# State space layers with column-tiled narrow projections, a block-diagonal B and C product, and one normaliser per layer

### What does this kernel compute?

```python
zxbcdt = u @ in_w.T                      # 128 -> 256 z, 256 x, 16 B, 16 C, 8 dt
z = zxbcdt[..., :DIN]
xBC = zxbcdt[..., DIN:DIN + CONV_DIM]
dt2 = zxbcdt[..., DIN + CONV_DIM:]
dt_fw = softplus(dt2[..., :NH] + dt_bias); dt_bw = softplus(flip(dt2[..., NH:], 1) + dt_bias)
xBC = silu(causal_conv(xBC, conv_w, conv_b))
xs, Bm, Cm = xBC[..., :DIN], xBC[..., DIN:DIN + DST], xBC[..., DIN + DST:]
y_fw = scan(x4, dt_fw, A, Bm, Cm)        # h = exp(dt A) h + dt x B^T ; y = h C
y_bw = flip(scan(flip(x4), dt_bw, A, flip(Bm), flip(Cm)))
y = shift_right(y_fw) + shift_left(y_bw)
y = y + xs * repeat(xs @ fcD_w.T + D, HD)
yz = y * silu(z)
y = yz * rsqrt(mean(yz ** 2, -1) + 1e-05) * norm_w
return y @ out_w.T
```

### What was edited?

The 8 columns of dt are projected by four matmuls of 512 tokens onto the four 32-column tiles of TensorE's output partitions, copied, and turned back by four transposes, in place of 16 matmuls with `u` as weights. B and C (32 rows) are projected in the same way, so that their convolution and SiLU work on 128x512 and not on 32x2048, straight from PSUM. B and C are written to DRAM and read back into `bexp` and `cexp`, one block of 16 rows for each sequence of a group, by 16 DMAs per layer with 64-byte runs; one matmul per group then gives the 16 (18 with the shifts) columns that mask and reduce gave. The skip sums use column tiles as well. Transposes are kept in 8 copies of 512 columns, not in 16 of 256. The x projections come ahead of the z projections, and `z` gets its SiLU as it leaves PSUM. The reciprocal is done once per layer on 128x512, after all chunks, with each chunk's sum of squares on a tile of 32 partitions, and spread to 128 partitions by a matmul with a selector; `pp` has four buffers, not two. The next layer waits for one chunk of `u` at a time. The stage ahead loads 6 more small tensors.

```diff
@@ sync, in each layer
-                        sp.dma_start(dram_c, bc[DST:2 * DST, :]).then_inc(c_out, 16)
-                        sp.wait_ge(c_out, layer * 16 + 16)
-                        sp.dma_start(cpad[:, 1:TOK + 1], dram_c).then_inc(c_in, 16)
+                        for c in range(CH):
+                            sp.dma_start(dram_bc[:, c * CW:(c + 1) * CW], bc[32 * c:32 * c + 32, :]).then_inc(bc_out, 16)
+                        sp.wait_ge(bc_out, layer * 16 * CH + 16 * CH)
+                        rows = dram_bc.rearrange("n (g r t) -> r n g t", r=GRP, t=SEQ)
+                        for r in range(GRP):
+                            of = slice(DST * r, DST * r + DST)
+                            sp.dma_start(bexp[of, :, SEQ * r:SEQ * r + SEQ], rows[r, 0:DST],
+                                         allow_slow_non_contiguous=True).then_inc(bc_in, 16)
+                            sp.dma_start(cexp[of, :, 1:SEQ + 1], rows[r, DST:2 * DST],
+                                         allow_slow_non_contiguous=True).then_inc(bc_in, 16)
@@ tensor
-                        for g in range(NG):
-                            ins = pe.matmul(ps[:, 4, g * 8:(g + 1) * 8], u[:, g * P:(g + 1) * P], w_in[:, 544:552],
-                                            start=True, stop=True)
-                        ins.then_inc(proj_dt, 1)
+                        for c in range(CH):
+                            pe.wait_ge(u_done, layer * CH + c + 1)
+                            ins = pe.matmul(ps[32 * c:32 * c + 32, 1, :], w_in[:, 520:552], u[:, c * CW:(c + 1) * CW],
+                                            start=True, stop=True)
+                        ins.then_inc(proj_dt, 1)
+                        for c in range(CH):
+                            ins = pe.matmul(ps[32 * c:32 * c + 32, 0, :], w_in[:, 512:544], u[:, c * CW:(c + 1) * CW],
+                                            start=True, stop=True)
+                        ins.then_inc(proj_bc, 1)
...
-                            for d in range(2):
-                                ins = pe.matmul(ps[:, b, d * P:(d + 1) * P], bc[0:DST, g * P:(g + 1) * P],
-                                                cpad[:, g * P + 2 * d:g * P + 2 * d + P], start=True, stop=True)
-                            ins.then_inc(g_done, 1)
-                            for k in range(2):
-                                ins = pe.transpose(ps[:, 2 + b, k * P:(k + 1) * P], cv[:, k, g * P:(g + 1) * P], ident[:, :])
-                            ins.then_inc(xt_done, 1)
-                            for k in range(2):
-                                ins = pe.matmul(ps[:, 5, g * NHD:(g + 1) * NHD], cv[:, k, g * P:(g + 1) * P],
-                                                fcd[:, k, :], start=(k == 0), stop=(k == 1))
+                        pe.wait_ge(bc_in, layer * 256 + 256)
+                        for g in range(NG):
+                            ins = pe.matmul(ps[:, 2, g * (SEQ + 2):(g + 1) * (SEQ + 2)], bexp[:, g, :], cexp[:, g, :],
+                                            start=True, stop=True)
+                        ins.then_inc(g_done, 1)
+
+                        pe.wait_ge(silu_done, layer * 3 + 2)
+                        pe.wait_ge(projd, layer * UNITS + UNITS)
+                        for c in range(CH):
+                            turn_cv(pe, layer, 0, c)
+                        skip_sums(pe, 0)
...
+                        pe.wait_ge(rs_ready, layer + 1)
+                        for c in range(CH):
+                            pe.matmul(ps[:, BANK + c, :], sel[32 * c:32 * c + 32, :], rs[32 * c:32 * c + 32, :],
+                                      start=True, stop=True).then_inc(spread, 1)
@@ vector
-                            link(dve.tensor_tensor(v, ps[:, b, 0:2 * P].rearrange("p (d r t) -> p d r t", d=2, t=SEQ),
-                                                   bmask[:, :].unsqueeze(1).unsqueeze(3).broadcast_to([P, 2, GRP, SEQ]), ALU.mult))
-                            dve.tensor_reduce(gc[:, g, :, :], v.rearrange("p d r t -> p d t r"), AX, ALU.add).then_inc(g_used, 1)
...
-                            if c >= 1:
-                                gate_and_norm(dve, link, layer, c - 1)
-                        gate_and_norm(dve, link, layer, CH - 1)
+                            if c >= 1:
+                                gate_rows(dve, layer, c - 1)
+                        gate_rows(dve, layer, CH - 1)
+                        dve.wait_ge(rs_done, layer + 1)
+                        link(dve.reciprocal(rs[:, :], rs[:, :]))
+                        dve.sem_inc(rs_ready, 1)
+                        dve.wait_ge(o_kept, layer * CH + CH)
+                        for c in range(CH):
+                            dve.wait_ge(spread, layer * CH + c + 1)
+                            dve.tensor_tensor(u[:, c * CW:(c + 1) * CW], pre[:, 0, c * CW:(c + 1) * CW], ps[:, BANK + c, :],
+                                              ALU.mult).then_inc(u_done, 1)
```

More of the change, by code:

```diff
@@ new lines, in project, with turn_cv @@
+                def project(pe, layer, n):
+                    if n >= 4:
+                        pe.wait_ge(projd, layer * UNITS + n - 3)
+                    c, c0 = n % CH, COLS[n // CH]
+                    pe.matmul(ps[:, BANK + n % 4, :], w_in[:, c0:c0 + P], u[:, c * CW:(c + 1) * CW],
+                              start=True, stop=True).then_inc(proj, 1)
+                def turn_cv(pe, layer, k, c):
+                    if k == 1:
+                        pe.wait_ge(xt_used, layer * 2 * CH + c + 1)
+                    for j in range(4):
+                        g = 4 * c + j
+                        ins = pe.transpose(ps[:, BANK + c, j * P:(j + 1) * P], cv[:, k, g * P:(g + 1) * P], ident[:, :])
+                    ins.then_inc(xt_done, 1)
@@ new lines, in skip_sums, with products @@
+                def skip_sums(pe, k):
+                    for c in range(CH):
+                        ins = pe.matmul(ps[32 * c:32 * c + 32, 3, :], fcd[:, k, :], cv[:, k, c * CW:(c + 1) * CW],
+                                        start=(k == 0), stop=(k == 1))
+                    return ins
+                def products(pe, layer, c):
+                    for g in range(4 * c, 4 * c + 4):
+                        pe.wait_ge(p_ready, layer * NG + g + 1)
+                        if c >= 2:
+                            pe.wait_ge(y_used, layer * 2 * CH + 2 * (c - 1))
+                        for h in range(NHD):
+                            lo = HD * (h % 2)
+                            ins = pe.matmul(ps[lo:lo + HD, BANK + 2 * (c % 2) + h // 2, (g % 4) * P:(g % 4 + 1) * P],
+                                            xtok[:, g, h * HD:(h + 1) * HD], pp[:, g % 4, h, :],
+                                            start=True, stop=True)
+                        ins.then_inc(y_done, 1)
@@ L387, in _ @@
+                        skip_sums(pe, 0)
+                        pe.wait_ge(silu_done, layer * 3 + 3)
+                        skip_sums(pe, 1).then_inc(skip_sum, 1)
+                        turn_cv(pe, layer, 1, 0)
+                        pe.wait_ge(skip_kept, layer + 1)
+                        for j in range(4):
+                            ins = pe.transpose(ps[:, 3, j * P:(j + 1) * P], skp[:, j * P:(j + 1) * P], ident[:, :])
                         ins.then_inc(skip_done, 1)
-                        pe.wait_ge(xt_used, layer * NG + NG)
@@ L390, in _ @@
-                        pe.wait_ge(g_used, layer * NG + NG)
+                        for c in range(1, CH):
+                            turn_cv(pe, layer, 1, c)
+                        pe.wait_ge(xt_used, layer * 2 * CH + 2 * CH)
                         for c in range(CH):
[L392 to L399, removed]
-                                                    start=True, stop=True)
-                                ins.then_inc(y_done, 1)
+                            products(pe, layer, c)
@@ L409, in _ @@
                     with act.Fori(0, 2) as layer:
[L410 to L417, removed]
@@ new lines, in keep_turned, with square @@
+                        def keep_turned(k, c):
+                            act.wait_ge(xt_done, layer * 2 * CH + CH * k + c + 1)
+                            act.copy(xtok[:, 4 * c:4 * c + 4, k * P:(k + 1) * P],
+                                     ps[:, BANK + c, :].rearrange("p (j n) -> p j n", j=4)).then_inc(xt_used, 1)
+                        def square(c):
+                            act.wait_ge(y_used, layer * 2 * CH + 2 * c + 2)
+                            if c >= 2:
+                                act.wait_ge(ssq_done, layer * CH + c - 1)
+                            act.activation(sq[:, c % 2, :, :], cv[:, :, c * CW:(c + 1) * CW], ACT.Square).then_inc(sq_done, 1)
@@ L423, in _, with keep_out @@
+                        def keep_out(c):
+                            act.wait_ge(o_done, layer * CH + c + 1)
```

(121 more changed lines are left out.)

167 lines of the change are left out of this document (71 added, 96 removed).

### What did one profiled run look like?

One profiled execution on the slowest core, in us unless ns is written; L12 is line 12 of the kernel. 1 busy time (PEld: TensorE's weight loads), 2 busy tenths in 40 slices (PEclk: granted clock), 3 DMA queues, 4 the chain that ended last, 5 costly groups with the idle time before them and its releaser, 6 DMA issues. The chain is left out here.

```text
span 3784.4 us, 106734 instructions
## 1 busy us (share of the span) xinstructions
PE 3154.1 (83%) x43205; PEld 2143.6 (57%) x43282; DVE 2080.5 (55%) x4831; ACT 1561.5 (41%) x3966; POOL 284.9 (8%) x990
## 2 busy tenths in 40 slices
PE   7555679666599999999598999999999999997698
PEld 4434255333376766666254677767666777674344
DVE  2756667677555555555221555555555555555454
ACT  2212245455322222222211566666666666663433
POOL 1000110000000000000100000000000000001232
PEclk9575889878799999999799999999999999999899
DMA  2000020200100000000101333333333333330100
GB/s 102 3 0 3 6 50 10 92 0 0 47 1 0 0 0 0 0 0 0 56 20 36 87 91 91 90 89 89 91 91 92 91 92 89 89 91 27 69 33 39
DMA packets 278662, 175.64 MB, mean 46 GB/s; under 512 B 14470, under 2 KB 267990, under 8 KB 278540
## 3 DMA queue, kind: packets, MB, share of 16 engines
q1 hardware_dynamic: 275852, 171.68, 15.4%
q0 software_dynamic: 2752, 3.18, 0.5%
HBM read 164.09 MB, written 13.90 MB: 47 GB/s over the span
## 5 line engine op out<-in xcount | busy, mean ns | idle before, releaser
L1845 PE MATMUL ps<-de_hg,st_at 128*32 128x128 f32 x16384 | 516.2, 275 | 0.3 <-DVE st_at L2007 0.3
L1845 PEld LDWEIGHTS ps<-de_hg,st_at 128*32 128x32 f32 x16384 | 424.4, 110 | 31.6 <-DVE st_at L2007 0.5
L1910 ACT ACTIVATE st_th<-ps,st_sw 128x128 f32<-128x128 f32 x1024 | 291.9, 368 | 237.2 <-PE ps L1817 237.2
L1990 DVE TENSOR_TENSOR st_th<-ps,st_sw 128x512 f32<-128x512 f32 x256 | 177.0, 692 | 163.3 <-PE ps L1817 163.3
L1257 PEld LDWEIGHTS ps<-sa_xt,w_wq 128*128 128x128 f32 x2048 | 234.1, 193 | 11.0 <-issue 9.2
L1257 PE MATMUL ps<-sa_xt,w_wq 128*128 128x128 f32 x2048 | 237.3, 277 | 1.9 <-ACT sa_xt L1373 1.9
L1328 PE MATMUL ps<-sa_wo,sa_ct 128*128 128x512 f32 x512 | 226.4, 600 | 13.2 <-issue 13.2
L1806 PE MATMUL ps<-st_hk,st_cwt 112*32 112x128 f32 x4096 | 164.7, 278 | 82.4 <-DMA st_hk<-padded_alignments 79.1
L1817 PE MATMUL ps<-st_fs,st_waf 32*128 32x128 f32 x4096 | 186.5, 296 | 16.1
L2268 PE MATMUL ps<-rf_wb,rf_sp 128*128 128x512 bf16 x737 | 175.4, 385 | 16.9 <-DVEq L2399 15.3
L1806 PEld LDWEIGHTS ps<-st_hk,st_cwt 112*32 112x32 f32 x4096 | 100.2, 109 | 147.5 <-ACT st_gt L1929 93.6
(11 more groups left out here) (384 smaller groups left out, 5911.8 us busy)
## 6 DMA issues: line engine op xcount, KB each, us to landing
st_hk<-padded_alignments SPq DMA_DIRECT2D x254, 448.0 KB, 3.6
X<-in_x_dram SPq DMA_DIRECT2D x16, 512.0 KB, 9.0
out_dram<-X SPq DMA_DIRECT2D x16, 512.0 KB, 2.7
w_wq<-in_Wq_perm_dram SPq DMA_DIRECT2D x1, 4096.0 KB
sa_wo<-in_Wo_perm_dram SPq DMA_DIRECT2D x1, 4096.0 KB, 14.4
gate_inputs<-dp_ro SPq DMA_DIRECT2D x16, 256.0 KB, 2.3
st_rin<-gate_inputs SPq DMA_DIRECT2D x128, 32.0 KB, 3.3
rf_wf<-in_weightT_dram SPq DMA_DIRECT2D x8, 512.0 KB, 8.1
```

The source lines that it names most:

```text
L1845: ins = pe.matmul(R[g][32 * q:32 * q + 32, :], at[g][:, b, :], hg[:, BG * g + b, q * P:(q + 1) * P], start=False, stop=(b == BG - 1), tile ...
L1910: ins = act.activation(th[g][:, b, :], sums(g, 0)[:, b // 2, (b % 2) * P:(b % 2 + 1) * P], ACT.Tanh, bias=sw[g][:, b:b + 1])
L1990: dve.tensor_tensor(th[g][:, 4:8, :].rearrange("p (k s) n -> p k s n", s=2), sums(g, 1).rearrange("p k (s n) -> p k s n", s=2), sw[g][:, 4 ...
```

### How long did it take before?

| what | value |
|---|---|
| time, median of 3 runs | 3789.64 us (3786.74 to 3790.00) |
| profiled execution: its time, its span | 3786.36 us, 3784.4 us |
| busy share of the span: TensorE, VectorE, ScalarE | 83%, 55%, 41% |
| first state space layer, first matmul to last write of `u` | 64.51 to 238.54 us |
| second layer ends | 412.62 us |
| granted TensorE clock over the whole span | 0.929 |

### What happened to the run time?

The edit saved 4.7% of the run time.

The changed kernel takes 3611.32 us (median of 4 runs, 3607.76 to 3612.49), the kernel before 3789.82 us in the same comparison: a ratio of 0.9529, with a 95% interval from 0.9512 to 0.9545, or 178.5 us less. The profiled execution spans 3610.2 us at a granted clock of 0.949.

What follows compares the result with a forecast made beforehand. The prediction held that no engine bounds a layer, only a TensorE-VectorE ladder. Terms of 83 us plus 6 for waits gave 89 instead of 174 per layer; with 3 per layer for loads, it forecast 3626 us, range 3604 to 3656.

Steps and rivals of the forecast that it cites:

- start term: Start of each layer: about 9 us until the narrow convolution can begin.
- allowance of 6 us: Added to each layer's 83 us sum for steps that wait on TensorE at a low clock.
- No engine bounds a layer; it is a ladder between TensorE and VectorE: Both layers before the change, 174 us each: TensorE and VectorE wait on each other, in rounds of 46 us.
- VectorE should become the engine that sets a layer: Both layers after the change: VectorE sets the time, about 89 us per layer in place of 174.
- rest of softplus and masks: In each layer, softplus and its masks were given 10 us.
- wide convolutions: In each layer, the two wide convolutions stay as they were, at 26 us.
- combining: In each layer, the combining step was given 8.5 us.
- spreading and gating: In each layer's chunks, spreading and gating were given 16 us.
- tail with one reciprocal: End of each layer: 9 us, with the reciprocal paid once instead of four times.
- the loads of B and C from DRAM: 16 short-run DMAs per layer, issues ending 36 to 54 us in, TensorE needing them at 47; 3 us added.
- The strongest way to a slower kernel: Short runs do not overlap, 16 loads take over 110 us per layer, time near 3800 us; slower: chance 0.02.

### Why was the prediction right?

The prediction was 3626 us, in a range from 3604 to 3656; the time is 3611.3. The direction, the place and the engine were right, and the saving came out 15 us larger than forecast. Per layer that is 7 us: a start term 5 us too large and 3 us for loads that never reached the path, less 1 us of small misses. The chunks and the tail took 7 us more than their terms, and an allowance of 6 us, made for another reason, covered most of that, which is luck.

**The main cause.** The kernel before did not run out of an engine; VectorE stood idle for 68.4 of the 174.0 us of a layer. The kernel after leaves it 17.3 us of idle time and takes 38 us of work from it (105.6 to 67.6 us): 51 and 38 make the 89 us that a layer lost. Of the 38 us, 16 are the mask and reduce of the rounds, 10 three of four reciprocals, and 8 the narrow convolution. That it is the waits, and not only the smaller amount of work, was shown both ways. With TensorE's product of B and C, half of its turned blocks and the skip sums merely held back until the wide convolutions were over, no instruction more or less, the two layers took 192.3 us in place of 169.4. With the reciprocal put back into every chunk they took 204.2; of these 34.8 us more, 20 are the reciprocals' own time and the rest waits. In the kernel before, moving one exponential ahead of twelve copies gave 17.3 us, the block-diagonal product alone 28.9 and the single reciprocal alone 27.4. These three sum to 73.6 of 178.7 us. The rest lies in the other parts (the narrow convolution on 512 columns, x ahead of z, turned blocks under the second convolution, four product buffers) and in what the parts do together; no run shows how it is shared out.

**"No engine bounds a layer; it is a ladder between TensorE and VectorE": right, with a correction.** In the stretch of the rounds it was one engine. With the mask and reduce taken away from VectorE, TensorE still took 1.17 us per round at half clock (a granted clock of 0.50), and VectorE waited 15.0 us for its end. What removed that was putting the work under the convolutions: with it held back behind them again, the kernel after lost 11.4 us per layer.

**"VectorE should become the engine that sets a layer": right.** It is busy 67.6 of 84.9 us; the two wide convolutions, 25.6 us, run without a wait.

**The sum by terms.** I had 83 us for a layer, 6 for waits on TensorE and 3 for the loads, 92 in all; the layer took 84.9.

| term | predicted, us | measured, us |
|---|---|---|
| until the narrow convolution begins | 9 | 4.0 |
| narrow convolution | 4 | 4.7, and 0.6 of softplus between |
| rest of softplus and masks | 10 | 9.3 |
| wide convolutions | 26 | 25.6 |
| combining | 8.5 | 8.7 |
| spreading and gating | 16 | 20.0, with 5.3 of waits on TensorE |
| tail with one reciprocal | 9 | 12.1, with 6.3 of waits |
| further waits on TensorE | 6 | in the rows above |
| the loads | 3 | 0 |

*The term that was mis-sized most: "about 9 us until the narrow convolution can begin".* It took 4.0. The 9 us came without a working, so what in them was too large stays open. What the trace shows is that the eight matmuls onto 32-column tiles ran side by side: their 16 passes of 512 columns took 3.95 us at a granted clock of 0.50, 0.25 us each, where a full-width pass of 512 columns in the kernel before took 0.85 us from one to the next at that level of 1.2 GHz. The Trainium skill, "TensorE: Matmul & The Clock Gate", section "Part 3: Packing small matmuls — row/col tiling", says that matmuls on different tiles of the array run concurrently, and gives 2.38 times for three column tiles; this trace agrees, with 3.4 times for four.

*The step that failed: the loads of B and C from DRAM, "I expect them near the edge, worth 0 to 13 us per layer".* The upper end came from the issue of a load of single elements, 2.17 us, which the prediction called a load of such a kind; the lower end, 1.06 us per issue, came from no row that it names. An issue of 256 runs of 64 bytes took 0.65 us, and the first began 14.5 us into the layer, not 19. The last landed after 26.7 us, not after 36 to 54. TensorE stood ready for them after 22.5 us, not 47, but its wait of 4.28 us lay under VectorE's convolutions, for VectorE asks for the product only after 44.1 us. With sixteen more such loads ahead of them the landing moved to 38.0 us, and both layers together took 4.7 us more, so there were some 8 us in hand.

*The chunks and the tail were short by 7 us together.* The 16 us for spreading and gating left room for hardly more than the work, which took 14.7 us, but VectorE waited 1.99 and 3.26 us for TensorE, which does a chunk's sums and output projection (3.9 us) ahead of products that VectorE is waiting for. The tail is a wait of 5.00 us for square, sums and root, the reciprocal of 3.35, a wait of 1.27 for the matmuls that spread it, and 2.48 for the four scalings of the output; the 9 us came without a working. The 6 us that the prediction added for steps that wait on TensorE at a low clock cover this by luck: the granted clock from the first product to the end of the layer was 0.98.

**The strongest way to a slower kernel** in the prediction, loads of 110 us and more per layer, did not come: from the first issue to the last landing they took 12.2 us.

### What carries over to other kernels?

Before thinning out an engine's work, list what it waits for in its own order: here 66 us of VectorE's waits per layer had six causes. Moving two lines of ScalarE cut one of them from 13.1 to 0.4 us, let a new one of 3.0 us come up, and made those ahead of the reciprocals 3.4 us longer, so what is gained is less than the wait that goes. TensorE's work at half clock cost nothing under VectorE's wide convolutions, and 11.4 us per layer behind them. A chain through three engines (square, sum, root, reciprocal) in the middle of a loop was worth batching here, and more buffers in the loop may be worth trying with it: with two the gain was 13 us per layer, with four, and the rest of the change, 21. No run shows the buffers alone.

### What did the runs show of the hardware?

Four matmuls of 32 output columns, on four column tiles, ran at once: 0.25 us per pass of 512 columns at half clock, against 0.85 for a full-width pass. The same holds for four matmuls of 32 rows each: the eight passes of the matmul that spreads the reciprocal took 1.14 us at a granted clock of 1.00, 0.14 us each. Passes that followed each other on one column tile gained nothing: the sums of squares of a chunk took 1.90 us for four passes of 32 output columns, 0.48 each, where the output projection with all 128 took 1.98 us for four.

The product of B and C, with 18 streamed columns, took 0.22 us for each pass (32 in 7.02 us), about as much as a pass of 128 columns in the turned blocks right behind it (16 in 3.65 us, 0.23 each). Both ran at a granted clock of 0.50 and loaded new weights of 128x128 for each pass; 18 columns were hardly cheaper than 128.

A load of 256 runs of 64 bytes took 0.65 us to issue, and 16 of them landed within 12.2 us of the first issue. A load of 256 single elements took 2.17 us to issue, so the number of pieces alone does not set the price.
